# Gated cross-attention and expert FFN on 8 cores: first stage reordered, both heads of a slot in one score product

**Profiler page.** One profiled execution on the slowest core, in us unless ns is written; L12 is line 12 of the kernel. 1 busy time (PEld: TensorE's weight loads), 2 busy tenths in 40 slices (PEclk: granted clock), 3 DMA queues, 4 the chain that ended last, 5 costly groups with the idle time before them and its releaser, 6 DMA issues.

```text
span 62.5 us, 1644 instructions; the slowest of 8 cores (59.4 to 62.5 us)
## 1 busy us (share of the span) xinstructions
PE 52.6 (84%) x700; PEld 33.9 (54%) x700; DVE 26.0 (42%) x57; ACT 25.3 (41%) x54; POOL 4.0 (6%) x15
## 2 busy tenths in 40 slices
PE   3999457999788993999979869399999999999920
PEld 3997146598466771867847634043554444545500
DVE  3441332379918753341952422037068203633030
ACT  5230065003156363186661494065583249530300
POOL 4500001000000066000000000000000000000000
PEclk9999995589999999999999999999999999999999
DMA  0989999999999999999999962000000000011002
GB/s 0 169 147 251 187 250 308 314 308 299 318 351 338 341 302 310 331 332 364 262 231 246 301 155 76 3 0 10 0 0 0 5 10 5 0 45 39 0 0 84
DMA packets 4119, 10.46 MB, mean 167 GB/s; under 512 B 464, under 2 KB 1232, under 8 KB 3856
## 3 DMA queue, kind: packets, MB, share of 16 engines
q1 hardware_dynamic: 4112, 10.36, 57.9%
HBM read 10.10 MB, written 0.26 MB: 166 GB/s over the span
## 4 chain that ended last, share of the span: by engine, by line
PE 66%; DVE 10%; DMA 8%; issue 6%; ACT 4%; SPq 2%
PE psum L700 17%; PE psum L732 9%; DMA x_sb<-in_early 8%; PE psum L551 7%; PE psum L603 7%; PE psum L640 5%; DVE negmax L379 4%; PE psum L670 4%; PE psum L526 3%; DVE qm L372 3%; PE psum L715 3%; PE psum L595 3%; PE psum L651 2%; PE psum L538 2%; ACT probs L277 2%
## 5 line engine op out<-in xcount | busy, mean ns | idle before, releaser
L379 DVE TENSOR_REDUCE negmax<-psum 128x2 bf16<-128x512 f32 x16 | 10.4, 684 | 9.2 <-PE psum L551 9.2
L700 PE MATMUL psum<-w,x2T 128*32 128x352 f32 x128 | 11.2, 464 | 1.1 <-issue 1.1
L277 ACT ACTIVATE probs<-psum 128x1024 f32<-128x1024 f32 x8 | 8.2, 1021 | 5.0 <-PE psum L603 5.0
L551 PE MATMUL psum<-ks,qm 32*128 32x256 f32 x64 | 9.5, 467 | 0.6 <-DVE qm L372 0.4
L603 PE MATMUL psum<-qm,ks 32*128 32x128 f32 x128 | 8.3, 272 | 0.0
L603 PEld LDWEIGHTS psum<-qm,ks 32*128 32x128 f32 x128 | 7.4, 186 | 0.0
L640 PE MATMUL psum<-probs,v_sb 128*32 128x128 f32 x128 | 5.5, 278 | 1.7 <-issue 1.1
L700 PEld LDWEIGHTS psum<-w,x2T 128*32 128x32 f32 x128 | 3.7, 109 | 5.8 <-issue 5.6
L551 PEld LDWEIGHTS psum<-ks,qm 32*128 32x128 f32 x64 | 5.6, 218 | 1.5 <-DVE negmax L379 0.6
L488 PE MATMUL psum<-ones 128*128 128x128 bf16 x36 | 4.0, 313 | 1.1 <-DVE ones L350 1.1
L640 PEld LDWEIGHTS psum<-probs,v_sb 128*32 128x32 f32 x128 | 3.2, 109 | 3.2 <-issue 1.5
(11 more groups left out here) (69 smaller groups left out, 59.3 us busy)
## 6 DMA issues: line engine op xcount, KB each, us to landing
w<-in_w SPq DMA_DIRECT2D x16, 352.0 KB, 10.5
w2a<-in_w2a SPq DMA_DIRECT2D x2, 1024.0 KB, 18.6
w2b<-in_w2b SPq DMA_DIRECT2D x2, 384.0 KB, 20.4
wo_sb<-in_wo SPq DMA_DIRECT2D x1, 384.0 KB, 11.4
kin_sb<-in_early SPq DMA_DIRECT2D x1, 256.0 KB, 3.8
wq<-in_early SPq DMA_DIRECT2D x1, 256.0 KB, 4.6
out<-fin SPq DMA_DIRECT2D x2, 128.0 KB, 1.7
x_sb<-in_early SPq DMA_DIRECT2D x1, 132.0 KB, 2.5
```

Of the source, the lines that this page charges most:

```text
L277: act.activation(probs[:, n % NG].rearrange("p i r t q -> p (i r t q)"), sT_ps[n % 2].rearrange("p i c -> p (i c)"), ACT.Exp, scale=SCALE) ...
L379: dve.tensor_reduce(negmax[:, half, i, 0:PAR], max_ps(u), AX_X, ALU.max, negate=True)\
L551: last = pe.matmul(max_ps(u)[:, r, :], qm[tile_rows(i), half, r, :], ks[tile_rows(i), b, g, :], start=True, stop=True)
L700: last = pe.matmul((gate_ps, up_ps)[t][n][rows, :], x2T[:, b, k, rows], w13[:, c, k, e, t, :], start=(k == 0), stop=(k == DT - 1))
```

**Starting point.**

| what | value |
|---|---|
| time, median of 3 (range) | 64.2 us (64.06 to 64.9) |
| profiled execution: time, span of the slowest core | 64.29 us, 62.5 us |
| spans of the 8 cores | 59.4 to 62.5 us |
| mean granted clock of the cores | 0.965 to 0.973; core 6 0.993 |
| TensorE matmul (PE) | 52.6 us busy (84%), 700 instructions |
| TensorE weight load (PEld) | 33.9 us (54%) |
| VectorE, ScalarE | 26.0 us (42%), 25.3 us (41%) |
| chain that ended last, shares | PE 66%, VectorE 10%, DMA 8%, issue 6%, ScalarE 4% |
| query weights wq: issued at, issue to landing | 1.65 us, 4.6 us |
| first transpose of x starts, takes | 6.00 us, 0.48 us |
| copy of it on ScalarE (L264), first shift product (L571) start | 8.13 us, 16.33 us |

**Computes.**

```python
# x (8, 256, 256), ctx (8, 256, 128); 16 heads of 16; layernorm without weights
q = layernorm(x) @ Wq + bq;  k = ctx @ Wk + bk;  v = ctx @ Wv + bv      # split in heads
attn = softmax(q k^T / 4)                                               # per head
x = x + tanh(g_xattn) * ((attn v) @ Wo + bo)
y = layernorm(x).reshape(batch, 8 experts, 32 tokens, 256)
x = x + tanh(g_ffn) * ((silu(y @ w1[e]) * (y @ w3[e])) @ w2[e])         # 704 hidden, expert e for its tokens
```

**Change tried.** The score product of a slot takes the masked queries of both heads side by side (256 columns) instead of one head (128 columns), so there are half as many. The shift of both heads is added by one product of 512 columns per PSUM bank with a matrix of ones as weights, for which the maxima of the two heads are turned into two separate 128-row planes by two products instead of four; the picking matrix goes. The warm-up is 8 products of 512 columns instead of 36 of 128. In the first stage the work of the second batch (statistics, transpose, query masks) is placed later on each engine.

```diff
-WARM = 36
+WARM = 8
-        ones = sb("ones", [P, P], BF16)
+        ones = sb("ones", [P, 4 * P], BF16)
-        negmax = sb("negmax", [P, NH, QUAD, SLOT], BF16)
-        shift = sb("shift", [P, 2, P], BF16)
+        negmax = sb("negmax", [P, NH, PAR, QUAD, SLOT], BF16)
+        shift = sb("shift", [P, 2, PAR, P], BF16)
-        probs = sb("probs", [P, NG, 2, PAR, KT, P])
+        probs = sb("probs", [P, NG, 2, KT, PAR, P])
-        shift_ps = psum[:, 0, 0:P]
+        shift_ps = psum[:, 0, 0:PAR * P].rearrange("p (r q) -> p r q", r=PAR)
-        q_ps = [psum[:, 7, 0:P], psum[:, 2, 0:P], psum[:, 0, 0:P], psum[:, 0, P:2 * P]]
+        q_ps = [psum[:, 7, 0:P], psum[:, 2, 0:P], psum[:, 7, 0:P], psum[:, 7, P:2 * P]]
...
# ScalarE
             inv_std1(0)
-            inv_std1(1)
             copy_xT(0)
             keys(0, 0)
+            keys(0, 1)
+            inv_std1(1)
+            grow_gates()
             copy_xT(1)
-            keys(0, 1)
-            grow_gates()
             values(0)
...
# VectorE
             stats1(0)
             norm1(0)
+            queries(0, 0)
             stats1(1)
+            queries(0, 1)
+            dve.wait_ge(negmax_zero, 1)
             norm1(1)
-            queries(0, 0)
-            dve.wait_ge(negmax_zero, 1)
             two_max(0)
-            queries(0, 1)
             two_max(1)
             two_max(2)
-            two_max(3)
+            for u in range(3, 6):
+                two_max(u)
             queries(1, 0)
             queries(1, 1)
-            for u in range(4, 10):
+            for u in range(6, 10):
                 two_max(u)
...
# TensorE
-                    pe.matmul(psum[:, 6, 0:P], ones[:], ones[:], start=True, stop=True)
+                    pe.matmul(psum[:, 6, :], ones[:, 0:P], ones[:], start=True, stop=True)
...
# turn_shift
-                    pe.wait_ge(qm_ready, NB * DT)
+                    pe.wait_ge(xT_ready, NB)
-                for i in range(QUAD):
-                    last = pe.matmul(shift_ps[tile_rows(i), :], negmax[:, half, i, :], identb[:],
+                for r in range(PAR):
+                    last = pe.matmul(shift_ps[:, r, :], negmax[:, half, r].rearrange("p i c -> p (i c)"), identb[:],
                                      start=True, stop=True)
...
# add_shift
-                    pe.matmul(sT_ps[pair][:, i, r * D:(r + 1) * D], pick[rows, r, :],
-                              shift[rows, half % 2, :].unsqueeze(1).to_broadcast([SLOT, KT, P]), start=True, stop=False)
+                    pe.matmul(sT_ps[pair][:, i, :], ones[rows, 0:P],
+                              shift[rows, half % 2].unsqueeze(1).to_broadcast([SLOT, KT, PAR, P]), start=True, stop=False)
...
# add_scores
-                    last = pe.matmul(sT_ps[pair][:, i, at:at + P], ks[rows, b, g, t * P:(t + 1) * P],
-                                     qm[rows, half, r, :], start=False, stop=(t == KT - 1))
+                    last = pe.matmul(sT_ps[pair][:, i, t * D:(t + 1) * D], ks[rows, b, g, t * P:(t + 1) * P],
+                                     qm[rows, half].rearrange("p r q -> p (r q)"), start=False, stop=(t == KT - 1))
...
# the program's list
             project_q(0, 0)
+            project_q(0, 1)
+            score_maxima(0, 1, 2, 3)
+            project_v(0)
             transpose_x(1)
-            score_maxima(0, 1, 2, 3)
-            project_q(0, 1)
-            project_v(0)
             project_q(1, 0)
             project_q(1, 1)
             score_maxima(4, 5)
```

More of the change, by code:

```diff
@@ L55, in gated_xattn_expert_ffn @@
         identb = sb("identb", [P, P], BF16)
-        ones = sb("ones", [P, P], BF16)
+        ones = sb("ones", [P, 4 * P], BF16)
         eps = sb("eps", [P, 1])
         mask = sb("mask", [P, PAR])
-        first_rows = sb("first_rows", [P, PAR])
-        pick = sb("pick", [P, PAR, P], BF16)
         kin_sb = sb("kin_sb", [P, LKV + D])
@@ L150, in gated_xattn_expert_ffn @@
         ones_ready, eps_ready, mask_ready = sem("ones_ready"), sem("eps_ready"), sem("mask_ready")
-        rows_ready, pick_ready = sem("rows_ready"), sem("pick_ready")
         negmax_zero, v_ones = sem("negmax_zero"), sem("v_ones")
@@ L218, in _ @@
             pool.tensor_copy(identb[:], ident[:]).then_inc(identb_ready, 1)
-            pool.memset(negmax[:].rearrange("p n i c -> p (n i c)").bitcast(F32), 0.0).then_inc(negmax_zero, 1)
-            pool.wait_ge(rows_ready, 1)
-            pool.tensor_copy(pick[:], first_rows[:].unsqueeze(2).to_broadcast([P, PAR, P])).then_inc(pick_ready, 1)
+            pool.memset(negmax[:].rearrange("p n r i c -> p (n r i c)").bitcast(F32), 0.0).then_inc(negmax_zero, 1)
             pool.wait_ge(g_grown, 1)
@@ L276, in exp @@
                     act.wait_ge(pv_done, n - NG + 1)
-                act.activation(probs[:, n % NG].rearrange("p i r t q -> p (i r t q)"),
+                act.activation(probs[:, n % NG].rearrange("p i t r q -> p (i t r q)"),
                                sT_ps[n % 2].rearrange("p i c -> p (i c)"), ACT.Exp, scale=SCALE).then_inc(exp_done, 1)
@@ L354, in _ @@
                 .then_inc(mask_ready, 1)
-            dve.tensor_reduce(first_rows[:], ident[:].rearrange("p (i c) -> p c i", i=QUAD)[:, 0:PAR, :], AX_X, ALU.add)\
-                .then_inc(rows_ready, 1)
             def stats1(b):
@@ L378, in two_max @@
                 dve.wait_ge(max_scores, u + 1)
-                dve.tensor_reduce(negmax[:, half, i, 0:PAR], max_ps(u), AX_X, ALU.max, negate=True)\
+                both = negmax[:, half].rearrange("p r i c -> p (r i c)")[:, i * SLOT:P + i * SLOT + PAR:P + 1]
+                dve.tensor_reduce(both, max_ps(u), AX_X, ALU.max, negate=True)\
                     .then_inc(max_done, 1)
@@ L523, in project_q @@
                 elif g == 0:
-                    pe.wait_ge(xT_ready, NB)
+                    pe.wait_ge(qm_ready, 1)
                 for k in range(DT):
@@ L579, in await_score @@
                 if n == 0:
-                    pe.wait_ge(pick_ready, 1)
                     pe.wait_ge(k_ready, DT + 1)
@@ L588, in await_score, with add_shift @@
                     pe.wait_ge(exp_done, n - 1)
-            def add_shift(n, r):
+            def add_shift(n):
                 half, pair = divmod(n, 2)
@@ L594, in add_shift, with add_scores @@
                     rows = tile_rows(2 * pair + i)
-                    pe.matmul(sT_ps[pair][:, i, r * D:(r + 1) * D], pick[rows, r, :],
-                              shift[rows, half % 2, :].unsqueeze(1).to_broadcast([SLOT, KT, P]), start=True, stop=False)
-            def add_scores(n, r, t):
+                    pe.matmul(sT_ps[pair][:, i, :], ones[rows, 0:P],
+                              shift[rows, half % 2].unsqueeze(1).to_broadcast([SLOT, KT, PAR, P]), start=True, stop=False)
+            def add_scores(n, t):
                 half, pair = divmod(n, 2)
@@ L601, in add_scores @@
                 for i in range(2):
-                    rows, at = tile_rows(2 * pair + i), r * D + t * P
-                    last = pe.matmul(sT_ps[pair][:, i, at:at + P], ks[rows, b, g, t * P:(t + 1) * P],
-                                     qm[rows, half, r, :], start=False, stop=(t == KT - 1))
-                if r == PAR - 1 and t == KT - 1:
+                    rows = tile_rows(2 * pair + i)
+                    last = pe.matmul(sT_ps[pair][:, i, t * D:(t + 1) * D], ks[rows, b, g, t * P:(t + 1) * P],
+                                     qm[rows, half].rearrange("p r q -> p (r q)"), start=False, stop=(t == KT - 1))
+                if t == KT - 1:
                     last.then_inc(sT_done, 1)
@@ L610, in score @@
                 await_score(n)
-                for r in range(PAR):
-                    add_shift(n, r)
+                add_shift(n)
+                for t in range(KT):
                     for u in ahead:
-                        score_max(u, r)
-                    for t in range(KT):
-                        add_scores(n, r, t)
+                        score_max(u, t)
+                    add_scores(n, t)
             def score_two(n):
@@ L620, in score_two @@
                 await_score(n + 1)
[L621 to L626, removed]
+                add_shift(n)
+                add_shift(n + 1)
+                for t in range(KT):
+                    add_scores(n, t)
+                    add_scores(n + 1, t)
             def weigh_values(n):
@@ L633, in weigh_values @@
                 if n == 0:
-                    pe.wait_ge(qm_ready, 1)
+                    pe.wait_ge(qm_ready, NB * DT)
                 elif n == NG:
@@ L640, in weigh_values @@
                         last = pe.matmul(u_ps[tile_rows(j), group, :], v_sb[:, b, t, QUAD * group + j, :],
-                                         probs[:, n % NG, j // PAR, j % PAR, t, :], start=(t == 0), stop=(t == KT - 1))
+                                         probs[:, n % NG, j // PAR, t, j % PAR, :], start=(t == 0), stop=(t == KT - 1))
                 last.then_inc(pv_done, 1)
```

**Effect.** The edit saved 8.8% of the run time.

The changed kernel takes 58.42 us (58.38 to 58.54), the one before 64.16 us beside it: a ratio of 0.912, 95% interval 0.910 to 0.914. Forecast were 60.8 us, range 59.2 to 62.7. It is faster, and by 2.4 us more than forecast.

The account below looks back on a forecast made before the run. Up to the first shift product a chain hopping between engines was taken to bound the kernel, then TensorE's stream and the end as before. 64.2 - 3.5 + 0.3 = 61.0, set to 60.8 us for part of the clock cost; range 59.2 to 62.7.

Parts of the forecast that it names:

- The wait for the second x leaves the chain: First stage: first x copied after its own transpose, near 6.5; first query product at 6.85, 1.7 us earlier.
- The new order gains 3.5 us up to the first shift product: Up to the first shift: start at about 12.4 to 13.3 against 16.3, 3.5 us gained, give or take 0.5.
- The stretch of low clock stays where it is: After TensorE's idle stretch at 7 to 8.5: idling gets shorter, low clock stays; an escaping core gains another 1.5 us.
- the open term: The clock, 0.60 after TensorE's idle stretch; left in place, though part of the lower-clock cost may go, so 60.8.
- Half as many score products save instructions, not time: Score products: merging saves issue slots, not time, since columns per row group set the pace and those stay.
- The parts add, and the stalls are independent of the clock: Whole kernel: terms simply added, 64.2 - 3.5 + 0.3 = 61.0; stalls for code not mentioned.
- The wider shift copies: Shift stage: four copies twice as wide, about 0.1 us each, 0.3 us lost in all.
- The warm-up's form: Before the first key product: the new warm-up streams nearly as many columns; no time assigned.
- The rival, a warm-up that lets the clock fall: Shorter warm-up, scattered small products: two low-clock stretches into the score stage, some 1.7 us each, about 66; slower: 0.05.

**Why the prediction was too cautious: one term oversized, two left out.**

The main cause, outright: the gain of 5.7 us (64.16 to 58.42) has three parts. TensorE stopped stalling for its own code (2.5 us of stalls in the slowest core before, 0.2 to 1.6 us in the others, none after), its clock no longer fell to half in the first stage (1.4 to 1.8 us in the slowest core by the traces, 2.4 us by a run), and the first stage's chain became shorter by 0.9 to 1.5 us. The ends of the slowest cores' chains differ by 6.05 us: 2.67 up to the first shift, where clock and order act together, and 2.46 of stalls. That leaves 0.9 us behind the first shift that I can't assign; half of it stands beside the stall in the first gate products, which took 1.72 us without the stall before and 1.24 after.

**The wait for the second x leaves the chain, and the first query product starts earlier.** Right. The first query product was put at 6.85 us and came at 7.29, from 8.55.

**The new order gains 3.5 us up to the first shift product (the one that turns the maxima), with the clock left as it was.** The direction was right, and the first four score maxima ended at 12.5 us where 12.3 was forecast. The size was wrong, and for two reasons. The measured gain is 2.67 us, and it holds the clock. On the one core of the kernel before that kept 1.00 in that stretch, the shift came at 14.57 us, against 13.66 after: 0.9 us for the order. That is the fastest core before against the slowest after. With the merged products alone, the six cores that kept 1.00 had it at 14.2 to 15.2 us, the eight of the changed kernel at 12.8 to 13.7: 1.4 us between the medians. Between query product and shift the full-clock core before took 6.34 us, the slowest 7.78 (1.4 us more), the changed kernel 6.37: the chain of masks and maxima that I read as a cost of the order was long on the slowest core because TensorE ran at half rate in it. And the new chain, with its maxima done at 12.5, still waits for TensorE to finish the second x's query products and two more maxima (1.16 and 1.06 us). With the merged products in the old order, and the wait for the second x filled with useless products, the kernel took 59.9 us, so by runs the order's own part is 1.5 us.

**The stretch of low clock stays where it is.** Wrong, and the larger share of the first stage's gain. It was named as the open term and priced at 1.5 us on a core that escapes, but the sum left it in. After the change TensorE is busy 2.87 of 3.00 us from 6 to 9, where the slowest core before had 1.36, and no core falls to half. That the idle stretch is the cause was shown from both sides: seven useless products in the wait, in a kernel that has the merged products and the old order, took it from 62.3 to 59.9 us, and the one core that fell in its profiled execution was the one where the filler left 1.50 us of the wait, against 0.63 or less on the others; putting the second x's statistics back ahead in the changed kernel, and nothing else, took it from 58.4 to 61.2 us or more, with cores at half rate again. The metric is the slowest of eight cores, so it is enough for one of them to fall.

**Half as many score products save instructions, not time.** This term was put at nothing, and it is the step that failed by most. Its reading of the rows was right: 0.86 us for both heads after, twice 0.45 before. But the instructions had a price that stood in the page as "issue 6%" and that I did not follow. In the slowest core before, TensorE stood still for 1.09, 0.30 and 1.07 us, each time ending 2.3 to 2.6 us after a block of its code began to load; such stalls stood before the same three products on all cores. With the merged products alone in the old order no core stalled, on as many blocks of code (5); with the new order alone, on the old products, seven of eight cores stalled for 1.0 to 2.4 us at the first of these places. In the changed kernel, 28 or 62 extra warm-up products brought a stall back only once in sixteen cores, and then of 0.34 us. What the traces show is that the fetch starts earlier with the merged products: 95 or more recorded products ahead of the first place on seven of eight cores, against at most 67 on the eight with the same order and warm-up and the old products. Why it does stays open. My reading, argued and not shown, is that a fetch takes some 2.3 us, and is hidden when TensorE's queue holds that much work: with half as many products of twice the columns, the queue holds more time when the fetch comes. The Trainium skill, page "TensorE: Matmul & The Clock Gate", section "Architectural detail: the array is 16× 32×32, not 1× 128×128", gives that queue as 64 deep; no run here measures its depth. Whether the score products or the shift products did it was not tried apart.

**The parts add, and the stalls are independent of the clock.** The sum took this for granted. They are not independent: with the order alone, three cores lost their clock right behind a stall of 1.8 us or more in the score stage, the stalls themselves grew (3.8 us in the slowest core, which kept its clock, against 2.5 before), and 62.7 us was all that came of a first shift some 3 us earlier. On one chip, where the kernel before took 63.5 us, the order alone gave 62.7 and the products alone 62.3, and both with the old warm-up 58.4: the two gains of 0.8 and 1.2 us make 2.0, and together they were 5.1. Each half removed one idle stretch of TensorE and left the other, longer stalls or the wait with the low clock behind it, to pull the slowest core back.

**Smaller terms.** The wider shift copies took 0.385 us instead of 0.278, as forecast. The warm-up's form is neutral: 58.38 us with the old one. The rival, a warm-up that lets the clock fall, did not happen.

**What to carry to other kernels.**

When "issue" shows in the chain at one place for a microsecond, look whether the instruction queue moved a packet just before it; if so, fewer and longer products ahead of that place may be worth more than their streaming time says, as here. Price a chain on a core that kept its clock before you call it a cost of the order, and compare the cores' spans by their granted clock first. Two idle stretches of TensorE can each hold back the slowest core, so a change that removes one may show its gain only when the other is gone.

**What the runs showed of the hardware that was not expected.**

- A code fetch of TensorE (one packet of 16 KB, mostly 0.9 to 1.3 us on its queue beside weight loads at about 300 GB/s) ended in a stall of 0.2 to 2.4 us at least once in each of the 16 cores profiled with the old products, and in one of the 48 with the merged ones (0.34 us). The 30 stalls with the old products stood before three fixed products, 125 recorded products apart, and ended 2.2 to 2.8 us after the packet's start.
- The clock's fall is not fixed by the wait's length: in the kernel before, core 7 fell after idling 1.64 us ahead of the first query product and core 6 kept 1.00 after 2.23 us. With the merged products alone, two cores of eight fell after the same kind of wait.
- A falling clock cost a core about 2 us of span: 59.5 against 57.1 to 57.8 us in one execution of the kernel with the filled wait.
